# Graph attention over 8192 nodes on eight cores: a new plan for codes, masks, shift chains, copies and turns

### Which function is being tuned?

```python
h = jnp.maximum(_layernorm(x, axis=-1), 0.0)                 # x: 8192 x 64
Wh, We = h @ W, entity_embs @ W                              # W: 64 x 64
scores = (Wh @ a1)[:, None] + (We @ a2)[None, :]             # 8192 x 8192
e = jnp.where(scores > 0, scores, 0.2 * scores)
e = jnp.where(adj > 0, e, -9e15)                             # adj: 8192 x 8192 int32, 0 or 1
attention = jax.nn.softmax(e, axis=1)
h_prime = attention @ entity_embs + h
return x + jax.nn.elu(h_prime)
```

### What does the change do?

The blocks, buffers and instructions stay. The new lists move codes, masks, levels, shift chains, row copies, copies of sums, turns, merges, scalings and ratios to other steps, and give some codes and masks to another engine. The value `MASK_LEAD` goes from 3 to 8: GpSimd may mask a tile once the exponent of eight tiles before is made, so it may run eight tiles ahead of VectorE.

```diff
-FIND_AT = [0, 5, 5, 5, 7]
-LEVELS_AT = [0, 5, 5, 6, 7]
-CHAIN_AT = [0, 3, 3, 2, 3]
+FIND_AT = [10, 5, 5, 6, 7]
+LEVELS_AT = [9, 5, 5, 6, 7]
+CHAIN_AT = [16, 3, 3, 3, 4]
 CHAIN_END_AT = [max(at - 1, 0) for at in CHAIN_AT]
 COMPARE_AT = [max(at - 2, 1) for at in CHAIN_AT]
-SPREAD_AT = [0, 4, 4, 4, 4]
-ROWS_AT = [0, 2, 2, 2, 2]
-
-COPY_AT = [1, 3, 1, 1, 0]
-COPY_DENS_AT = [1, 2, 1, 10, 0]
-TURN_AT = [0, 7, 2, 10, 0]
-MERGE_AT = [3, 11, 14, 14, 0]
-
-SCALE_AT = [0, 9, 13, 15, 15]
-RATIO_AT = [0, 6, 1, 13, 3]
-CHAIN_AFTER, ROWS_AFTER = 10, 8
+SPREAD_AT = [6, 4, 5, 5, 6]
+ROWS_AT = [10, 3, 3, 2, 4]
+
+COPY_AT = [3, 6, 0, 6, 17]
+COPY_DENS_AT = [3, 3, 3, 4, 7]
+TURN_AT = [3, 7, 1, 10, 3]
+MERGE_AT = [8, 8, 13, 15, 4]
+
+SCALE_AT = [3, 10, 21, 17, 18]
+RATIO_AT = [0, 6, 3, 2, 1]
+CHAIN_AFTER = 2
+ROWS_AFTER = 7
 CHAIN = 3
 
 
-MASK_LEAD = 3
+MASK_LEAD = 8
...
-CODE_STEP = [-1, -1, -1, -1, -1, -1, -1, -1, -1, -1, -1, 1, 1, 1, 1, 1, 1, 2, 4, 5, 5, 7, 7, 7, 10, 10, 12, 12,
-             12, 12, 12, 12, 16, 16, 16, 16, 16, 18, 21, 21, 21, 22, 23, 24, 24, 25, 25, 25, 29, 31, 31, 31, 31,
-             31, 34, 35, 36, 36, 37, 37, 38, 38, 39, 39]
-
-CODES_BY = ("AAAAAAAA" "AAADADDAAA" "DDAADAAADDDDAA" "DDDAAAADADDDADAA" "ADDDAAADADDADADA")
-MASKS_ON = ("DPPDDPPP" "DPPPPPPDPP" "PPPPPPPPPPPPPP" "DPPPDPPPPPPPPPPP" "DPPPPPPDPPPPPPPP")
+CODE_STEP = [-1, -1, -1, -1, -1, -1, -1, -1, 2, 2, 2, 2, 2, 2, 2, 2, 2, 2, 3, 4, 6, 12, 12, 12, 12, 12, 12, 12, 12,
+             12, 12, 12, 14, 19, 19, 21, 22, 25, 25, 25, 25, 25, 25, 25, 25, 25, 25, 25, 30, 31, 31, 31, 33, 34, 38,
+             38, 39, 39, 39, 39, 40, 40, 40, 40]
+
+CODES_BY = ("AAAAAAAA" "DADDADADDA" "AAADDADADADDDA" "AAAADDADADADDAAA" "DDAAAAAADDADDDAA")
+MASKS_ON = ("DPDPPPPD" "DPPPPPPPDP" "DDPPPPPDDDPPPP" "DPPPPPPPPPPPPPPP" "PDPPPPPPPPPPDPPD")
```

### Where does the old version spend its time?

One profiled execution on the slowest core, in us unless ns is written; L12 is line 12 of the kernel. 1 busy time (PEld: TensorE's weight loads), 2 busy tenths in 40 slices (PEclk: granted clock), 3 DMA queues, 4 the chain that ended last, 5 costly groups with the idle time before them and its releaser, 6 DMA issues.

```text
span 166.1 us, 3939 instructions; the slowest of 8 cores (162.1 to 166.1 us)
## 1 busy us (share of the span) xinstructions
PE 134.6 (81%) x1250; PEld 50.4 (30%) x1250; DVE 138.3 (83%) x201; ACT 122.5 (74%) x131; POOL 91.6 (55%) x80
## 2 busy tenths in 40 slices
PE   0598393789968999666999979999989969999850
PEld 0436230452212332221433423343322313333220
DVE  0799598167969899789999997999899999996564
ACT  3140774486699996969999799999998779886411
POOL 3009900060530890626998950978686797998200
PEclk9999959755999999999999999999999999999998
DMA  3998999999999999999999999996000000000001
GB/s 96 263 237 275 391 311 327 345 314 336 349 330 347 324 319 283 311 330 313 344 345 322 318 331 356 325 315 220 22 6 0 0 4 0 0 6 0 0 0 63
DMA packets 10323, 36.43 MB, mean 219 GB/s; under 512 B 1216, under 2 KB 1472, under 8 KB 10304
## 3 DMA queue, kind: packets, MB, share of 16 engines
q1 hardware_dynamic: 10224, 36.18, 67.6%
q10 hardware_dynamic: 80, 0.02, 0.2%
HBM read 35.93 MB, written 0.26 MB: 218 GB/s over the span
## 4 chain that ended last, share of the span: by engine, by line
DMA 38%; PE 18%; DVE 15%; issue 14%; POOL 4%; ACT 4%; SPq 4%; DVEq 1%; POOLq 0%; ACTq 0%
DMA adj_slots<-adj 38%; DVE weights L601 11%; PE acc L814 9%; PE dens L827 5%; POOL codes L326 4%; PE spread L772 2%; SPq L280 2%; ACT weights L394 2%; SPq L276 1%; ACT codes L361 1%; DVE codes L588 1%; DVE codes L543 1%; DVE bare L682 1%; POOL bare_part L339 1%; ACT low L427 0%
## 5 line engine op out<-in xcount | busy, mean ns | idle before, releaser
L326 POOL TENSOR_TENSOR codes<-codes,shift_rows 128x512 int32<-128x512 int32 x55 | 75.6, 1398 | 46.0 <-ACT shift_rows L381 29.8
L601 DVE SCALAR_TENSOR_TENSOR weights<-u_rows,v_cols,codes 128x1024 f32<-128x1024 f32 x64 | 79.6, 1275 | 2.2 <-POOL codes L326 1.3
L394 ACT ACTIVATE weights<-weights,bias_cols 128x1024 f32<-128x1024 f32 x64 | 71.9, 1142 | 10.2 <-DVE weights L601 9.7
L814 PE MATMUL acc<-weights,ent_sb 128*32 128x512 f32 x512 | 66.5, 600 | 6.8 <-ACT weights L394 6.6
L361 ACT ACTIVATE codes<-adj_slots 128x1024 bf16<-128x1024 int32 x38 | 39.4, 1049 | 15.8 <-DMA adj_slots<-adj 15.7
L827 PE MATMUL dens<-weights,ones 128*32 128x512 f32 x256 | 33.8, 593 | 0.7 <-ACT weights L394 0.7
L814 PEld LDWEIGHTS acc<-weights,ent_sb 128*32 128x32 f32 x512 | 15.1, 109 | 38.9 <-issue 37.5
L772 PE MATMUL spread<-codes,ladder 128*32 128x512 bf16 x256 | 19.7, 391 | 5.0 <-ACT codes L361 4.9
L543 DVE TENSOR_SCALAR codes<-adj_slots 128x1024 bf16<-128x1024 int32 x26 | 18.8, 743 | 2.9 <-DMA adj_slots<-adj 2.9
L827 PEld LDWEIGHTS dens<-weights,ones 128*32 128x32 f32 x256 | 8.8, 110 | 17.5 <-issue 17.5
L772 PEld LDWEIGHTS spread<-codes,ladder 128*32 128x32 bf16 x256 | 8.2, 97 | 19.0 <-issue 16.9
(11 more groups left out here) (102 smaller groups left out, 82.4 us busy)
## 6 DMA issues: line engine op xcount, KB each, us to landing
adj_slots<-adj SPq DMA_DIRECT2D x64, 512.0 KB, 13.7
ent_sb<-ent SPq DMA_DIRECT2D x4, 512.0 KB, 8.5
xs<-x SPq DMA_DIRECT2D x1, 256.0 KB, 3.5
out<-result SPq DMA_DIRECT2D x2, 128.0 KB, 1.8
params_sb<-params ACTq DMA_DIRECT2D x1, 16.5 KB, 3.9
```

Source lines behind the costliest of these rows:

```text
L326: pool.tensor_tensor(slot, slot, shift_rows[:, b % 2, :].bitcast(I32), ALU.add).then_inc(masked_pool, 1)
L394: nc.scalar.activation(w, w, ACT.Exp, bias=bias_cols[:, s:s + 1]).then_inc(weights_ready, 1)
L601: dve.scalar_tensor_tensor(out=weights[:, s % W_SLOTS, :], in0=u_rows[:, :], scalar=v_cols[:, s:s + 1], in1=codes[:, s % CODE_SLOTS, :], o ...
L814: last = pe.matmul(acc[b % 2][h * F + k:h * F + k + STRIP, :], ent[:, s, k:k + STRIP], weights[:, s % W_SLOTS, h * BANK:(h + 1) * BANK], s ...
```

### How long did it take before?

| | |
|---|---|
| time, median of 3 runs | 166.6 us (166.49 to 167.47) |
| the profiled execution's own time | 167.87 us |
| span of its slowest core (all cores: 162.1 to 166.1) | 166.1 us |
| busy: PE / DVE / ACT / POOL | 134.6 / 138.3 / 122.5 / 91.6 us |
| share of the span | 81% / 83% / 74% / 55% |
| DMA | 36.43 MB, about 330 GB/s until about 115 us |
| codes by DVE / ACT | 26 / 38 |
| masks by DVE / POOL | 9 / 55 |

### Did it help?

Change in run time: +3.3%.

The changed kernel takes 173.06 us (median of six runs, 171.59 to 174.78) against 166.87 us (165.58 to 167.47) for the kernel before. The ratio is 1.033, with a 95% interval of 1.027 to 1.039. It is slower by more than 3%; the forecast was 164.8 us.

What follows compares the result with a forecast made beforehand. Adjacency tile arrivals until about 117 us, and nearly full VectorE and TensorE from block 2 on, were taken as limits. Terms of 1.3 + 0.9 + 1.27 + 0.7 - 2.4, or 1.8 us less, gave 164.8 us, range 162.9 to 167.4.

Steps and rivals of the forecast that it cites:

- Block 2 starts 1.3 us earlier: At block 2's start: mask moved to VectorE, earlier shift-row copy and three codes out of the way save 1.3 us.
- TensorE was treated as a limit: Where the change acts: TensorE, busy 18.85 and 19.67 us of 20, limits any gain to its few microseconds of idle.
- the last merge leaves the place ahead of the last exponent: On VectorE at the kernel's end: the last merge no longer stands before the last exponent, 0.9 us less.
- Four masks at 0.6 us each: On VectorE behind block 2's start: four net extra masks at 0.6 us each, 2.4 us more.
- VectorE's 1.27 us wait: On VectorE: GpSimd eight tiles ahead and two masks near the end leaving it remove this wait, 1.27 us less.
- The waits of 0.94 and 0.60 us: Waits for shift rows and last tiles: shrink with earlier row copies and later last codes, about 0.7 us less.
- The way to the other side: Near 89 us: eleven codes together at step 25 run the queue dry, 168.5 us; slower by over 1% had chance 0.13.
- The ending: Behind the last exponent: this stretch of 10.7 us stays as it was.

Runs made afterwards that it cites:

- first half of the places: Kernel before with only FIND_AT, LEVELS_AT, CHAIN_AT, SPREAD_AT and ROWS_AT of the change: 173.17 us against 166.14, ratio 1.043.
- second half of the places: Kernel before with only COPY_AT, COPY_DENS_AT, TURN_AT, MERGE_AT, SCALE_AT and RATIO_AT of the change: 170.25 us against 166.14, ratio 1.022.

### Why was the prediction wrong?

The main cause of the measured outcome, as far as one alone was shown to suffice, is the new order of the steps between the tiles: the early shift spreads and row copies, at which TensorE stands still, and the early merge, at which VectorE does. The kernel before with only these places changed took 171.57 us against 166.25, a ratio of 1.030 (1.022 to 1.038), and the whole change has 1.033 (1.027 to 1.039). All kernels with the new places, or with half of them, lie between 1.022 and 1.043, whatever codes, masks and lead they have; without them the new masks alone cost 0.4% (1.004, 1.000 to 1.009) and the lead of eight alone nothing (0.996, 0.992 to 1.000).

It is not the only cause. With the old places put back under the new codes, masks and lead, the kernel took 180.58 us, 1.087. So the rest of the change, taken together, suffices for a loss as well. As the new masks alone and the lead alone cost next to nothing, the new codes probably have a part in it, but this is not shown: the new codes alone on the old kernel were not tried. In the changed kernel itself the loss shows on this second side: from the last exponent of block 1 to the last of all VectorE spends 22.0 us on codes and masks instead of 12.5, and behind block 2's start it is idle for 0.9 us instead of 3.7. The two causes share the same microseconds: VectorE is busy there with more and longer codes and masks at moments at which it waits in the kernel that has the places alone. How much of the 3.3% belongs to which can't be said from these runs.

Step by step:

- **"Block 2 starts 1.3 us earlier: its first mask takes 0.69 us on VectorE instead of 1.3 to 1.6 on GpSimd, its shift row is copied sooner, and three codes are out of the way." This is the step that failed first.** It started 2.0 us later, at 79.7 us. The block before it was not late: its last exponent began at 75.47 us against 75.58. From there to block 2's first exponent it took 4.21 us instead of 2.07. VectorE and GpSimd in the kernel before:

```profile
75.58 1.27 DVE L601 SCALAR_TENSOR_TENSOR weights<-u_rows,v_cols,codes 128x1024 f32<-128x1024 f32 x1
76.77 0.73 DVE L578 TENSOR_TENSOR shift_diff<-shift 128x8 f32<-128x8 bf16 x1
...
76.19 9.18 POOL L326 TENSOR_TENSOR codes<-codes,shift_rows 128x512 int32<-128x512 int32 x7 [3.83 <-ACT shift_rows L381]
```

  VectorE and ScalarE in the changed kernel:

```profile
75.47 1.27 DVE L602 SCALAR_TENSOR_TENSOR weights<-u_rows,v_cols,codes 128x1024 f32<-128x1024 f32 x1
77.37 2.38 DVE L589 TENSOR_TENSOR codes<-codes,shift_rows 128x1024 int16<-128x1024 int16 x2 [0.55 <-ACT shift_rows L382]
...
68.95 1.06 ACT L362 ACTIVATE codes<-adj_slots 128x1024 bf16<-128x1024 int32 x1 [4.42 <-DMA adj_slots<-adj]
...
76.18 1.02 ACT L382 ACTIVATE shift_rows<-spread 128x1024 bf16<-128x1024 f32 x1 [1.44 <-PE spread L800]
```

  Before, GpSimd made the first mask beside VectorE's last exponent of block 1, so it cost VectorE next to nothing. On VectorE it stands behind that exponent, and not one mask does but two: VectorE's program has the mask of the next tile ahead of each exponent, and both tiles are now VectorE's. Beside GpSimd's own masks the two took 2.38 us, where 0.69 was costed; with the masks alone changed the two took 1.28.

  The rest, 0.55 us, is a wait for the shift row. The row was to be copied sooner because the copy stands one instruction sooner in ScalarE's program. But a place in a program is not a time: the copy waits for the spread, the spread for the shift, and the shift for the counts of the last tile. Moved ahead of its input, the copy only holds up what stands behind it. It began at 76.18 us, against 74.92 before, as block 2's last code began at 68.95 us, against 67.37 before; the transfers had run dry between 40 and 50 us (share 0.80 against 1.00). With the codes of the kernel before and a lead of 3 put back this code began at 67.40 us and the copy at 74.52. So the wait is the new codes', but without it block 2 still began only at 79.17 us, behind two masks of 2.36 us. The three codes, 1.88 us, did leave their place, and the merge of block 0, 0.17 and 0.68 us, came into it; but the shift was made 1.0 us later (74.71 us against 73.70), so the last exponent of block 1 began no sooner for it.
- **TensorE was treated as a limit, not as a queue.** Its busy share was read, and not what it does while a spread waits. In the changed kernel it waits 2.21 us at block 2's spread, against 1.28 us before. Its granted clock is 0.50 from 72 to 76 us, that is 1.2 GHz, where it was 1.00; but here it had fallen before that wait, which begins at 72.8 us, and behind 1.90 us of waiting for block 2's last code, so this fall is not the spread's. With the first half of the places changed alone it waited 3.15 us, 16 sums took 3.61 us instead of 1.94, and VectorE stood still for 3.33 us behind them. The Trainium skill, "TensorE: Matmul & The Clock Gate", Part 1, says that an idle TensorE falls to half its clock; the trace agrees (1.00 before the 3.15 us of idle time, 0.50 after).
- **The merges were costed by where they no longer are.** That the last merge leaves the place ahead of the last exponent, 0.9 us, was right: it stands at 159.25 us, behind it, and block 4 is 1.7 us shorter. That the merge of block 1 moves three exponents nearer to its turn was passed over. With the second half of the places changed alone, VectorE waited 2.78 us there. In the whole change this wait is not seen, since five codes stand ahead of the merge.
- **Four masks at 0.6 us each, 2.4 us more, with the codes at their old price.** The size was about right when the masks alone were changed: a mean of 0.681 us, 9.5 us for 14, and 0.4% in all. In the change they took 0.95 us each and the codes 1.00 instead of 0.74. Behind block 1's last exponent VectorE makes nine masks instead of four, in 9.0 us instead of 2.7, and the same 13 codes in 13.0 us instead of 9.7: 9.5 us more in all.
- **"GpSimd, eight tiles ahead, no longer stops, so VectorE's 1.27 us wait goes."** It went, and the waiting changed sides. In the kernel before, GpSimd is released by the end of an exponent and VectorE begins its code at once, so it is GpSimd that takes longer, 1.60 instead of 1.29 us. Running ahead, it is in the midst of a mask when VectorE begins: three codes that would take about 2 us took 4.72. With the lead alone changed the codes took 4.7 us more, but mostly where VectorE had waited for transfers, and the time did not rise. The Trainium skill, "SBUF — State Buffer", under "SBUF: two separate sides", says that VectorE in a two-port mode, or with two inputs in SBUF against a GpSimd instruction that reads SBUF, shares a port pair with GpSimd, and that whichever starts first has it for its whole instruction. The trace agrees: the codes and the masks got longer, and the exponents, which have an input in PSUM, stayed at 1.27 us. That the codes run in a two-port mode is shown by no run.
- **The waits of 0.94 and 0.60 us for a shift row and for the last tiles, 0.7 us less.** They went, to 0.23 us and nothing.
- **The way to the other side.** The forecast named the eleven codes at step 25, with transfers that run dry near 89 us and 168.5 us in all. They did run dry (a DMA share of 0.74 from 80 to 100 us), but with the old codes put back the ratio was 1.029, against 1.033, so the loss does not need them. The time also lay above the range, whose upper end was 167.4 us.
- **The ending** behind the last exponent stayed at 10.7 us, as forecast.

### What carries over to other kernels?

An instruction placed earlier in an engine's program than its input allows does not come earlier; it makes everything behind it wait. So for each moved step, read when its input is ready in the trace of before, and what stands behind it in the queue. On a schedule in which two engines are over 90% busy, lists like these do not add up: one half of the places cost 4.3%, the other 2.2% and both 3.0%, and putting back one part of a plan can be far worse than the plan. And work that a helper does beside the main engine costs that engine nothing until it is moved onto it: read what stood in its gap before. Before a helper engine is let run ahead, look whether the helped one shares something with it: its waits may have kept the two apart.

### What did the runs show of the hardware that was not expected?

A short instruction of VectorE beside GpSimd's masks does not always wait only for the mask that is under way. Most waits were up to 1.1 us (1.78 against 0.68 us), less than one mask of 1.28. But with the old places put back under the new codes, masks and lead, where GpSimd had fifteen masks without a pause, one code of VectorE took 7.52 us and ended 0.56 us behind the last of them, so about five masks that began after it (estimated from 19.11 us for fifteen) went first. Three of the eight cores show this. On the other five the same three codes took about 4.7 us in all and GpSimd's fifteen masks about 21.5 instead of 19.11 us. What decides between the two was not tried.
